# Reciprocal roots of the layer norms: from a power on GpSimd to Ln, Exp and a Newton step

### Which function is being tuned?

```python
def _layernorm(x, axis=-1, eps=1e-05):
    m = jnp.mean(x, axis=axis, keepdims=True)
    v = jnp.var(x, axis=axis, keepdims=True)
    return (x - m) / jnp.sqrt(v + eps)

def reference(x, adj, ...):   # x: 16 x 512 x 128, adj: 512 x 512 with few nonzero entries
    h = jnp.maximum(_layernorm(x, axis=-1), 0.0)
    x = x + _L0_gnn_ref(h, adj, ...)   # graph attention, a sum over neighbours, an MLP: two more norms
    h = jnp.maximum(_layernorm(x, axis=-1), 0.0)
    x = x + _L1_gnn_ref(h, adj, ...)   # softmax over edges numbered by a running count of adj > 0
    h = jnp.maximum(_layernorm(x, axis=-1), 0.0)
    x = x + _L2_gnn_ref(h, adj, ...)   # L = eye - d[:, None] * adj * d[None, :], d = adj.sum(-1) ** -0.5
    h = jnp.maximum(_layernorm(x, axis=-1), 0.0)
    x = x + _L3_gnn_ref(h, adj, ...)   # attention over pairs of nodes
    return x
```

### What does the change do?

GpSimd's power disappears in all six norms and for the degrees. ScalarE takes Ln of the variance (epsilon as its bias) and Exp of -0.5 times that, and three dependent VectorE operations refine this by one Newton step. One table set with Ln and Exp is loaded at the start. The separate addition of epsilon on VectorE disappears. The lists of all four engines are new: the degrees move to the start, and GpSimd keeps only the matrix preparation.

```diff
 ORDER = {
     "pool": """
-        s_root.0 s_root.1 gin_diag layer_weights gin_low0 gin_low1 heads_root.0 degrees
-        gin_fix deg_diag gat_low.0 heads_root.1 gat_low.1 f_root.0 lap0 f_root.1 lap1 m_root.0 lap_eye m_root.1
-        lap_low0 lap_low1 n_root.0 n_root.1 p_root.0 p_root.1""".split(),
+        deg_diag gin_diag gin_low0 gin_low1 gin_fix gat_low.0 gat_low.1 lap0 layer_weights lap1 lap_eye lap_low0
+        lap_low1""".split(),
     "act": """
-        x_apply.0 x_apply.1 gin_eye x_turn.0 gat_mask x_turn.1 scores.0 gin_high project.0 exp.0 scores.1
-        project.1 exp.1 degrees gin_diag gat_out.0 edge_exp gin.0 gat_out.1 lap_scale deg_row gin.1 edge_high
-        mlp_apply.0 att_0 mlp_turn.0 att_1 mlp_apply.1 att_2 mlp_turn.1 att_3 l1_apply.0 l1_high.0 att_own
-        lap_high off.0 l1_apply.1 l1_high.1 off.1 l2_apply.0 l2_high.0 l2_turn.0 lap.0 u_high.0 l2_apply.1
-        l2_high.1 l2_turn.1 lap.1 u_high.1 l3_apply.0 l3_turn.0 pair_rows.0 l3_apply.1 l3_turn.1 pair_cols.0
-        pair_rows.1 pair_cols.1 pair_exp.0 pair_exp.1 late_high.0 late_high.1""".split(),
+        s_root.0 s_root.1 x_apply.0 x_apply.1 x_turn.0 gin_eye x_turn.1 degrees gat_mask scores.0 gin_high
+        project.0 exp.0 scores.1 project.1 exp.1 gin_diag lap_scale heads_root.0 gat_out.0 heads_root.1 gin.0
+        edge_exp gat_out.1 f_root.0 gin.1 mlp_apply.0 deg_row edge_high mlp_turn.0 f_root.1 att_0 att_1
+        mlp_apply.1 att_2 m_root.0 mlp_turn.1 att_3 l1_apply.0 l1_high.0 att_own m_root.1 lap_high l1_apply.1
+        off.0 l1_high.1 n_root.0 off.1 l2_apply.0 l2_high.0 l2_turn.0 lap.0 n_root.1 u_high.0 l2_apply.1
+        l2_high.1 l2_turn.1 lap.1 p_root.0 u_high.1 l3_apply.0 l3_turn.0 p_root.1 pair_rows.0 l3_apply.1
+        l3_turn.1 pair_cols.0 pair_rows.1 pair_cols.1 pair_exp.0 pair_exp.1 late_high.0 late_high.1""".split(),
     "dve": """
-        x_stats.0 own_share x_join.0 x_eps.0 x_stats.1 x_join.1 x_eps.1 x_apply.0 x_shift.0 x_shift.1 x_apply.1
-        score_weights biases edges bias_low count score_src.0 scores.0 column_counts row_starts row_counts
-        negmax.0 pick row_ends score_src.1 empty_rows pair_weights negmax2.0 pick_ends late_0 scores.1 late_1
-        weigh.0 negmax.1 late_2 edge_args negmax2.1 number recip.0 edge_max heads_stats.0 recip2.0 late_3
-        heads_join.0 late_4 first_col heads_var.0 edge_max2 heads_eps.0 weigh.1 heads_gain.0 heads_root.0
-        recip.1 heads_shift.0 one_hot heads_stats.1 recip2.1 heads_join.1 edge_negmax heads_var.1 late_from
-        heads_eps.1 heads_gain.1 heads_root.1 heads_shift.1 edge_sum late_from2 edge_sum2 edge_recip late_edges
-        edge_recip2 mlp_stats.0 edge_scale late_w_high mlp_join.0 late_w_low mlp_eps.0 late_diag mlp_shift.0
-        edge_low mlp_stats.1 mlp_join.1 mlp_eps.1 pair_masks mlp_shift.1 mlp_out.0 l1_stats.0 l1_join.0 l1_eps.0
-        l1_shift.0 l1_apply.0 att_own mlp_out.1 l1_stats.1 l1_low.0 l1_join.1 own.0 l1_eps.1 l1_shift.1
-        l1_apply.1 l1_out.0 late_none l2_stats.0 l1_low.1 l2_join.0 l2_eps.0 own.1 column_none l2_shift.0
-        l2_apply.0 late_mask l1_out.1 l2_low.0 l2_stats.1 l2_join.1 l2_eps.1 u_low.0 l2_apply.1 l2_shift.1
-        l2_low.1 l2_out.0 l3_stats.0 l3_join.0 u_low.1 l3_eps.0 l3_apply.0 l3_shift.0 l2_out.1 l3_stats.1
-        l3_join.1 l3_eps.1 l3_shift.1 l3_apply.1 pair_lrelu.0 pair_mask.0 pair_late.0 pair_late2.0 pair_max.0
-        pair_negmax.0 pair_lrelu.1 pair_late.1 pair_mask.1 pair_late2.1 pair_max.1 pair_sum.0 pair_negmax.1
-        pair_sum2.0 pair_recip.0 pair_sum.1 pair_scale.0 late_feats.0 pair_sum2.1 pair_recip.1 pair_scale.1
-        late_feats.1 late_low.0 late_low.1 l3_out.0 l3_out.1""".split(),
+        x_stats.0 own_share x_join.0 x_stats.1 s_root.0 x_join.1 x_shift.0 x_apply.0 score_weights s_root.1
+        x_shift.1 x_apply.1 biases edges bias_low count score_src.0 degrees scores.0 row_starts row_counts
+        negmax.0 row_ends pick negmax2.0 empty_rows late_0 score_src.1 pick_ends scores.1 weigh.0 negmax.1
+        late_1 recip.0 negmax2.1 number late_2 heads_stats.0 recip2.0 late_3 heads_join.0 weigh.1 heads_var.0
+        heads_gain.0 heads_root.0 recip.1 heads_shift.0 recip2.1 late_4 heads_stats.1 column_counts edge_args
+        heads_join.1 edge_max heads_var.1 edge_max2 heads_gain.1 edge_negmax heads_root.1 pair_weights
+        heads_shift.1 mlp_stats.0 edge_sum edge_sum2 edge_recip first_col late_from mlp_join.0 one_hot
+        edge_recip2 edge_scale f_root.0 late_w_high late_from2 mlp_shift.0 late_edges late_w_low late_diag
+        mlp_stats.1 edge_low mlp_join.1 f_root.1 mlp_shift.1 mlp_out.0 l1_stats.0 l1_join.0 m_root.0 l1_apply.0
+        late_none l1_shift.0 att_own mlp_out.1 l1_stats.1 l1_join.1 l1_low.0 column_none own.0 m_root.1
+        l1_shift.1 l1_apply.1 l1_low.1 l1_out.0 l2_stats.0 l2_join.0 own.1 n_root.0 l2_shift.0 l2_apply.0
+        l2_low.0 l1_out.1 pair_masks l2_stats.1 l2_join.1 n_root.1 u_low.0 l2_shift.1 l2_apply.1 l2_low.1
+        l2_out.0 l3_stats.0 l3_join.0 u_low.1 p_root.0 late_mask l3_shift.0 l3_apply.0 l2_out.1 l3_stats.1
+        l3_join.1 p_root.1 l3_shift.1 l3_apply.1 pair_lrelu.0 pair_mask.0 pair_late.0 pair_late2.0 pair_max.0
+        pair_negmax.0 pair_lrelu.1 pair_late.1 pair_mask.1 pair_late2.1 pair_sum.0 pair_max.1 pair_sum2.0
+        pair_negmax.1 pair_recip.0 pair_scale.0 pair_sum.1 late_feats.0 pair_sum2.1 pair_recip.1 pair_scale.1
+        late_low.0 late_feats.1 late_low.1 l3_out.0 l3_out.1""".split(),
...
@@ -309,11 +310,7 @@
                 return slice(k * TH, (k + 1) * TH)
 
             def prepare(name):
-                if name == "degrees":
-
-                    pool.wait_ge(S["deg"], 1)
-                    pool.tensor_tensor(small[:, K_D], small[:, K_DEG], mhalf[:], ALU.pow).then_inc(S["deg_root"], 1)
...
@@ -358,19 +355,8 @@
                     pool.tensor_tensor(w_l2d[:], w[:, L2A], w[:, L2C], ALU.subtract)
                     pool.tensor_tensor(w_l2e[:], w[:, L2C], w[:, L2C], ALU.add).then_inc(S["layer_weights"], 1)
 
-            def root(q, k):
-
-                pool.wait_ge(S[f"{k}_var"], q + 1)
-                pool.tensor_tensor(rstd[k][:, q, 1], rstd[k][:, q, 0], mhalf[:], ALU.pow).then_inc(S[f"{k}_rstd"], 1)
-
             def step(name, q):
-                if name in ("s_root", "f_root", "m_root", "n_root", "p_root"):
-                    root(q, name[0])
-                elif name == "heads_root":
-                    pool.wait_ge(S["g_var"], q + 1)
-                    pool.tensor_tensor(rstd["g"][:, q, 3], rstd["g"][:, q, 0], mhalf[:], ALU.pow).then_inc(
-                        S["g_pow"], 1)
-                elif name == "gat_low":
+                if name == "gat_low":
                     pool.wait_ge(S["g_hg"], q + 1)
                     pool.wait_ge(S["g_hi"], q + 1)
...
         def _(act):
             act.dma_start(cols[:], columns).then_inc(S["cols_loaded"], 16)
             act.dma_start(w_flat[:, 0:first], weights[:, 0:first]).then_inc(S["w_first_loaded"], 16)
+            act.preload_act_table_set("natural_log_exp_and_others")
+            chained = 0
+
+            def link(ins):
+
+                nonlocal chained
+                chained += 1
+                ins.then_inc(S["act_chain"], 1)
+                act.wait_ge(S["act_chain"], chained)
+
+            def guess(out, src, between, bias):
+
+                link(act.activation(between, src, ACT.Ln, bias=bias))
+                return act.activation(out, between, ACT.Exp, scale=-0.5)
 
             def prepare(name):
                 if name == "gat_mask":
...
                     act.wait_ge(S["adj_n_loaded"], 16)
                     for t in range(T):
                         ins = act.activation(scratch[:, t], adj_n[:, t], ACT.Copy, accum_out=small[:, K_DEG, t:t + 1])
-                    ins.then_inc(S["deg"], 1)
+                    link(ins)
+                    guess(small[:, K_G0], small[:, K_DEG], small[:, K_G1], 0.0).then_inc(S["deg_guess"], 1)
                 elif name == "edge_exp":
 
...
                 ins.then_inc(S[f"{k}_y2"], 1)
 
             def step(name, q):
-                if name == "x_turn":
+                if name in ("s_root", "f_root", "m_root", "n_root", "p_root"):
+                    k = name[0]
+                    act.wait_ge(S["consts"], 1)
+                    act.wait_ge(S[f"{k}_var"], q + 1)
+                    guess(rstd[k][:, q, 3], mv[k][:, q, :, 1], rstd[k][:, q, 0], eps_col[:]).then_inc(
+                        S[f"{k}_guess"], 1)
+                elif name == "heads_root":
+                    act.wait_ge(S["g_var"], q + 1)
+                    guess(rstd["g"][:, q, 3], rstd["g"][:, q, 2], rstd["g"][:, q, 0], eps_col[:]).then_inc(
...
                     dve.scalar_tensor_tensor(out=bias_hl[QUADRANT:QUADRANT + BIASES], in0=bias[0:BIASES],
                                              scalar=SPLIT, in1=bias_hl[0:BIASES], op0=ALU.mult,
```

(96 more changed lines are left out.)

### Where does the old version spend its time?

How to read it: one execution, slowest core, us unless ns; L and a number is a source line. 1 busy time by engine, 2 the same in 40 slices (tenths; PEclk the granted TensorE clock), 3 DMA queues, 4 the chain that set the end, 5 groups by cost and what they waited for, 6 DMA issues and landing times.

```text
span 121.7 us, 2051 instructions; the slowest of 8 cores (119.4 to 121.7 us)
## 1 busy us (share of the span) xinstructions
PE 101.1 (83%) x697; PEld 74.2 (61%) x697; DVE 92.9 (76%) x323; ACT 63.7 (52%) x139; POOL 39.9 (33%) x45
## 2 busy tenths in 40 slices
PE   4957889998999489992979890899999995986990
PEld 1233759596979334562767470347796893965980
DVE  0088999999999999999696969984347146669861
ACT  4007916739996147944788852217144214558520
POOL 7333083292016542374837079030300030200000
PEclk9995555569999967999599999769999999999999
DMA  1998910000000000000000000000000000000004
GB/s 43 190 325 256 328 45 5 3 0 0 0 3 0 0 0 0 8 0 0 0 0 0 0 0 0 5 0 0 0 5 0 0 0 0 3 5 0 0 0 172
DMA packets 1459, 4.25 MB, mean 35 GB/s; under 512 B 293, under 2 KB 554, under 8 KB 1194
## 3 DMA queue, kind: packets, MB, share of 16 engines
q1 hardware_dynamic: 1162, 3.94, 10.4%
q10 hardware_dynamic: 288, 0.20, 0.6%
HBM read 3.61 MB, written 0.52 MB: 34 GB/s over the span
## 4 chain that ended last, share of the span: by engine, by line
PE 44%; DVE 29%; ACT 9%; issue 5%; POOL 5%; DMA 5%; POOLq 0%; ACTq 0%
PE bank L1113 9%; DMA x_all<-x 5%; PE bank L1119 4%; PE bank L1120 4%; PE bank L1123 4%; PE bank L1277 3%; PE bank L1171 3%; PE bank L1128 3%; DVE g_pt L780 3%; DVE count L578 3%; DVE m_rstd L774 3%; ACT s_e L476 2%; ACT gat_mask L391 2%; DVE f_rstd L774 2%; DVE g_pt L823 2%
## 5 line engine op out<-in xcount | busy, mean ns | idle before, releaser
L1113 PEld LDWEIGHTS bank<-w,s_e 128*128 128x128 f32 x80 | 10.1, 191 | 2.3 <-issue 1.3
L1113 PE MATMUL bank<-w,s_e 128*128 128x128 f32 x80 | 10.5, 277 | 0.6 <-DVE s_e L944 0.6
L1009 PE MATMUL bank<-ones 128*128 128x512 f16 x17 | 6.6, 562 | 1.6 <-POOL mhalf L287 1.6
L1171 PE MATMUL bank<-s_h,g_pt 128*128 128x128 f32 x64 | 7.6, 277 | 0.0
L1171 PEld LDWEIGHTS bank<-s_h,g_pt 128*128 128x128 f32 x64 | 7.3, 192 | 0.1
L1128 PE MATMUL bank<-ident,g_pt 128*128 128x128 f32 x24 | 3.8, 279 | 4.2 <-DVE g_pt L780 3.2
L364 POOL TENSOR_TENSOR p_rstd<-p_rstd,mhalf 128x4 f32<-128x4 f32 x2 | 2.0, 1007 | 14.8 <-DVE p_rstd L769 14.8
L924 DVE TENSOR_TENSOR s_e<-bank,s_e 128x512 f16<-128x512 f32 x2 | 1.4, 690 | 5.9 <-ACT s_e L510 5.9
L470 ACT ACTIVATE s_e<-s_t,s_s 128x512 f32<-128x512 f32 x8 | 5.1, 710 | 1.3 <-DVE s_s L806 1.3
L323 POOL TENSOR_TENSOR gin_t<-adj_t,gin_t 128x1024 f16<-128x1024 f32 x2 | 4.4, 2205 | 4.2 <-ACT gin_t L400 4.2
L1088 PE MATMUL bank<-edge_wt,one_hot 128*128 128x512 f16 x8 | 3.8, 473 | 2.3 <-DVE edge_wt L727 2.3
(11 more groups left out here) (274 smaller groups left out, 314.2 us busy)
## 6 DMA issues: line engine op xcount, KB each, us to landing
adj_n<-adj_rows SPq DMA_DIRECT2D x1, 1024.0 KB, 9.3
adj_t<-adj_cols SPq DMA_DIRECT2D x1, 1024.0 KB, 12.5
w<-weights SPq DMA_DIRECT2D x1, 576.0 KB, 13.1
x_all<-x SPq DMA_DIRECT2D x2, 256.0 KB, 5.8
out<-x_all SPq DMA_DIRECT2D x2, 256.0 KB, 2.0
w<-weights ACTq DMA_DIRECT2D x1, 192.0 KB, 6.4
rows<-vectors SPq DMA_DIRECT2D x1, 192.0 KB, 10.4
cols<-columns ACTq DMA_DIRECT2D x1, 4.0 KB, 5.7
```

The costliest lines, as they stand in the source:

```text
L1009: pe.matmul(prep0[:], ones16[:], ones16[:].unsqueeze(1).broadcast_to([P, T, P]), start=True, stop=True)
L1113: ins = pe.matmul(b[:, c], f[:, c], m, start=(first and t == 0), stop=(last and t == T - 1))
L1171: ins = pe.matmul(bank_a[q][:, t * P:(t + 1) * P], g_pt[:, q, j, t * P:(t + 1) * P], s_h1[:, q, j], start=(j == 0), stop=(j == T - 1))
```

### How fast was the old version?

| what | value |
|---|---|
| time, median of 3 runs | 124.02 us (123.59 to 124.81) |
| profiled execution, its own time | 123.79 us |
| its span on the slowest core (core 1) | 121.7 us |
| spans of the eight cores | 119.4 to 121.7 us |
| TensorE matmul (PE) busy | 101.1 us (83%) |
| TensorE weight load (PEld) busy | 74.2 us (61%) |
| VectorE (DVE) busy | 92.9 us (76%) |
| ScalarE (ACT) busy | 63.7 us (52%) |
| GpSimd (POOL) busy | 39.9 us (33%) |
| mean granted TensorE clock on that core | 0.888 of full speed |

### Did it help?

The edit saved 7.8% of the run time.

The changed kernel takes 114.62 us (113.45 to 114.83) against 123.84 us of the kernel before in the same session: 0.922 of it, 95% interval 0.914 to 0.930. That is 9.2 us, more than twice the 4.0 us forecast. Ratios and differences in us are between fast runs (medians for the differences), as some runs of the kernel before were slowed on one die at a lower granted clock.

The account below looks back on a forecast made before the run. TensorE's matmuls were taken to fill 83% of the span, handoffs between TensorE, VectorE and ScalarE the rest. Savings of 1.3, 2.5 and 0.6 us less 0.4 us make 4.0 us, so 120.0 us, range 117.2 to 123.8.

Parts of the forecast that it names:

- the holds: In two layer norms (50 to 77 us), large GpSimd steps stretch VectorE work: a 2.30 us shift; later shift and applies, 4.49 us.
- The root by itself: At the norms, the new root saves little: an estimated 1.2 us with handoffs, against 1.39 us for GpSimd's power.
- the coincidence: At both norms GpSimd's large step starts with VectorE's shift; removing the power lets Newton step, shift and applies mostly finish first.
- the way to slower that the prediction named: GpSimd's products, weight differences and diagonal, unbroken, hold Newton operations: one more 2.3 us hold, 126.7 us; slower by over 1%: 0.12.
- 1.3 us at the first f norm: First of the two held norms: 1.3 us saved of the 2.3 us there.
- 0.4 us for more small VectorE operations: Loss from two or three of the added small operations, because VectorE is nearly full there: 0.4 us.
- The sum: Whole kernel: savings of 1.3, 2.5 and 0.6 us, less 0.4 us lost, give 4.0 us saved.
- 2.5 us at the m norm: Later held norm, shift and applies beside GpSimd's two subtractions: 2.5 us saved of 4.5 us.
- 0.6 us for everything earlier: Three earlier roots, each 0.2 us shorter with the new root: 0.6 us saved.

### Why was the prediction right about the holds and wrong about how many and how dear?

The kernel became 9.2 us faster (0.922, interval 0.914 to 0.930); 4.0 us, down to a low end of 117.2 us, had been forecast. The main cause is that GpSimd's large SBUF-to-SBUF steps no longer run against VectorE steps on the path. It is shown by the kernel before with nothing but five waits added on GpSimd, which keep these steps behind the VectorE work that they held up: with the old power and the old order it takes 115.41 us against 123.61, 8.2 us less.

- *The holds were said to be what the change removes.* Right. The shift of the first f norm fell from 2.30 to 0.15 us, that of the second graph's m norm from 2.08 to 0.16 us, its two applies from 2.41 to 0.60 us.
- *The root by itself was said to save little.* Right. At the last norm of the second graph, where nothing is held in either kernel, the way from VectorE's mean and variance to the start of the shift took 1.32 us before and 1.25 after; the 1.39 us that the prediction put against its 1.2 us was the power at the first f norm, beside VectorE work, and with VectorE idle the power takes 1.01 us. In the new order the old power, with GpSimd's subtractions kept behind the last m norm, takes 115.58 us (0.933, interval 0.924 to 0.942) against 114.62 us with the new root; the difference of about 1 us is not resolved.
- *Taking the power away was said to break the coincidence.* Only together with the new order. The new root in the old order takes 129.97 us, 6.4 us more than before: the Laplacian products and the diagonal then run on GpSimd without a break for 6.3 us (52.83 to 59.14 us), and two VectorE steps beside them last 2.29 and 4.46 us. This is the way to slower that the prediction named, priced there at 126.7 us, though the steps held were two ahead of the first f norm and, at the m norm, two Newton operations (1.77 and 2.04 us); the step lists are what avoided it. Some of the 6.4 us is probably our placing of a guess (Ln and Exp) in ScalarE's list, for which VectorE stood idle 3.49 us. The other way round, the new order with the power left on GpSimd takes 117.36 us against 123.61 and clears the f shifts (0.15 and 0.41 us), but not the m norm (2.08 and 2.48 us). At the m norm the new root, whose guess stands ahead of the cast in ScalarE's list, is what moved the subtractions behind the applies, with 0.01 us to spare: they start that much after the applies end.
- *1.3 us at the first f norm, less 0.4 us for more small VectorE operations.* Right in size, but in part by luck: the stage from ScalarE's first aggregation input to the first MLP output is 1.1 us shorter, and the new order with the old power makes it 1.6 us shorter, so here the new root costs 0.5 us rather than saving any. The second graph's f norm is still held: its four dependent operations meet GpSimd's weight differences and second Laplacian product one by one, 0.30, 0.38, 0.32 and 2.28 us. With the five waits, which clear this hold too, the stage is 3.5 us shorter than before. The sum counted one f shift of 2.3 us; there were two.
- *2.5 us at the m norm.* Too small: the stage that ends with it is 3.8 us shorter and the next one 0.5. Shift and applies became 3.7 us shorter together, and with nothing but the subtractions kept behind them that stage is 3.4 us shorter: nearly all of the hold was on the path, not somewhat more than half of the 4.5 us. The rest fits the first graph's m shift, 1.22 us before and 0.16 after. The stage behind it also ran at a granted clock of 0.75 before, after TensorE had waited 3.2 us for these applies, and at 1.00 after; with the subtractions' wait alone it runs at 1.00 too and TensorE is busy 5.3 us in it instead of 6.6.
- *0.6 us for everything earlier, 0.2 us at each of three roots.* This is the step that failed most: the first stage, up to ScalarE's first aggregation input, is 3.1 us shorter on the slowest core and 3.3 us by the median of the cores (41.2 to 37.8). The prediction counted only the length of the roots there and looked for no holds, though the trace of before had them: 1.0 us in the running counts (5.59 to 4.57 us) beside GpSimd's diagonal, 2.09 us in a 4-element operation beside the first half of another subtraction. Waits that take away these two holds alone gain 1.7 us (0.988, interval 0.982 to 0.995). Two more are in that trace at the stage's end: a 128x4 product of 1.06 us beside GpSimd's `gin_fix` and four 128x128 operations of 1.88 us beside its `deg_diag`, 0.16 and 1.14 us in the new order with either root and still held with the five waits. The new order with the old power has a first stage of 36.7 us by the median, 4.5 us shorter than before, so no new root is needed for it; how much of that is these two holds and how much TensorE's new list was not tried.

What the prediction saw at two places was there at ten in the trace of before. Beside those two it was in the running counts, the early 4-element operation, the second f shift (2.30 us), the first graph's m shift (1.22 us), and at four smaller places of 0.7 to 0.9 us each: the two at the end of the first stage and two more in the next (1.05 us in `recip2.1` and 1.16 us in `edge_recip2`, each beside a `gat_low`). The sum stopped at two. Waits for the subtractions alone gain 1.5 us and the two early waits alone 1.7, against 8.2 us for all five; the other three, at the f norms and the first m norm, were not run without them. By stages the five waits give 1.5 us in the first (median of the cores), 3.5 up to the first MLP output and 4.1 to the end of the m norm, less 0.5 in the stage behind it.

The sum also had no term for TensorE's clock. Its busy time fell from 101.1 to 94.0 us, and to 94.0 us with the five waits too, with the same 697 instructions. In the stage up to the first MLP output, where the granted clock was 0.83 before and 1.00 with the five waits, the same 84 matmuls took 16.7 us and then 14.0. The clock thus rose with the removal of the holds; how much of the 9.2 us it gives was not separated.

### What carries over to other kernels?

When a 128x4 operation on VectorE lasts as long as GpSimd's step beside it, look over the whole trace for every such pair, price each by the held row less its plain duration, and see which wait ends last there. A wait on GpSimd, which keeps a large step without haste behind the small ones on the path, can be worth more than a faster small step: here five such waits alone gave 8.2 us, where the whole change gave 9.2. Moving a small step off an engine also closes the gaps that it made between the large steps left there: with the new root in the old order the kernel became 6.4 us slower. A wait can also move a hold and not end it: the subtractions kept behind the m norm's applies then held VectorE's low half of that norm, 1.83 us instead of 0.67.

### What did the runs show of the hardware that was not expected?

Not every VectorE operation beside a large GpSimd step was held. While GpSimd's subtraction ran after the change, VectorE's products of a PSUM bank with an SBUF matrix went on almost undisturbed, 2.65 us for four beside 2.45 us for four when GpSimd was idle:

```profile
22.66 4.41 POOL L320 TENSOR_TENSOR gin_t<-adj_t,gin_t 128x1024 f16<-128x1024 f32 x2 [2.85 <-ACT gin_t L400]
```

```profile
25.31 2.65 DVE L853 TENSOR_TENSOR g_pt<-bank,adj_t 128x512 f32<-128x512 f32 x4
...
33.70 2.45 DVE L853 TENSOR_TENSOR g_pt<-bank,adj_t 128x512 f32<-128x512 f32 x4
```

The held shift reads two SBUF operands. The Trainium skill, "SBUF — State Buffer", section "Who interferes with whom", says that a VectorE instruction with two SBUF inputs contends with a GpSimd instruction that reads SBUF, that one with at most one SBUF input outside the 2-port modes does not, and that issue order decides who blocks; these rows agree, 2.28 us against 0.15 us for the same shift. Two SBUF operands are not the only case here: before, the m norm's applies and the early 4-element operation read one SBUF tensor each (with small per-row or constant scalars) and were held too, 2.41 us against 0.60 and 2.09 us against 0.16. What sets these apart from the products was not tried.

The old power on GpSimd lasted 1.38 us at the first f norm, beside VectorE's two operations of `late_dhl` (1.29 us together), against 1.01 us at the p norms with VectorE idle, and a 128x128 subtraction of weights on GpSimd 1.37 us beside VectorE's running counts, against 0.46 us when a wait put it after them: the hold seems to go both ways.
